# One attention and MLP layer on one core: a separate issue order for each of the two head groups, and row maxima taken with the mask on VectorE

## What was changed

The one list `order` becomes two lists, one for each group, and both are written anew. Three steps are split, so that the parts can stand apart: `q` and `k` (matmuls) from `qh` and `kh` (ScalarE's rounding), and `o` (the output projection) from `oa` (ScalarE's two squares) and `rc` (ScalarE's copy of the bank). The mask matmul, its two constants and the plain reduction go; every head of every unit is now masked and reduced by the custom operation of VectorE, one operation for each head.

```diff
-    order = ("v", "st", "mx", "nm", "vl", "st", "po", "pv", "norm", "mx", "st", "mx", "st", "mx", "q", "st", "mx", "ql",
-             "st", "po", "pv", "o", "mx", "st", "k", "mx", "kl", "st", "sqr", "xr", "po", "pv", "mx", "st", "mx", "st",
-             "po", "pv", "ln", "var", "mx", "st", "den", "mx", "rstd", "x", "y", "mx")
+    order = (("st", "st", "po", "mx", "st", "st", "v", "vl", "nm", "mx", "st", "mx", "st", "o", "q", "qh", "st",
+               "mx", "ql", "mx", "pv", "oa", "sqr", "po", "pv", "mx", "k", "kh", "st", "x", "mx", "mx", "st", "po",
+               "rc", "pv", "po", "kl", "mx", "mx", "ln", "st", "st", "den", "pv", "mx", "var", "mx", "rstd", "y"),
+             ("q", "mx", "nm", "st", "st", "po", "st", "st", "mx", "pv", "qh", "mx", "xr", "st", "st", "mx", "po",
+               "pv", "st", "ql", "mx", "po", "mx", "st", "k", "mx", "st", "mx", "kh", "st", "mx", "mx", "norm", "st",
+               "kl", "pv", "po", "ln", "pv", "mx", "den", "y", "mx"))
...
 # TensorE, max_unit
-                heads = max_units[x]
-                i, both = heads[0][1], len(heads) == 2
-                for m, (g, i, h) in enumerate(heads):
+                for m, (g, i, h) in enumerate(max_units[x]):
                     at = ((g * R + h) * NI + i) * P
                     width = max(256, (i + 1) * P)
                     last = mm(bank_max[x % 2][:, m * 256:m * 256 + width], qs[0:K3, par, at:at + P],
-                              ks[0:K3, par, g, 0:width], start=(m == 0), stop=not both)
-                if both:
-                    own_keys = bank_max[x % 2][:].rearrange("p (m n) -> p m n", m=2)[:, :, i * P:(i + 1) * P]
-                    last = mm(own_keys, pick[:], later[:], start=False, stop=True)
+                              ks[0:K3, par, g, 0:width], start=True, stop=True)
                 last.then_inc(s_sx, 1)
...
 # ScalarE
-            def first_norm_a(n):
+            def first_norm_squares(n):
                 wait(act, s_o, n + 1)
                 wait(act, s_x1, n)
                 A(sq_hi[:], bank_b[:], ACT.Square).then_inc(s_sq, 1)
                 A(sq[:], bank_b[:], ACT.Square).then_inc(s_sq, 1)
+
+            def first_norm_copy(n):
+                wait(act, s_o, n + 1)
+                wait(act, s_x1, n)
                 A(rc[:], bank_b[:], ACT.Copy).then_inc(s_rc, 1)
...
 # VectorE, max_unit
                 wait(dve, s_sx, NX * n + x + 1)
-                heads = max_units[x]
-                g, i, h = heads[0]
-                width = (i + 1) * P
-                at = (g * NI + i) * R + h
-                if len(heads) == 2:
-                    scores = bank_max[x % 2][:].rearrange("p (m n) -> p m n", m=2)[:, :, 0:width]
-                    V.tensor_reduce(mx[:, at:at + 2], scores, AX_X, ALU.max).then_inc(s_mx, 1)
-                else:
-                    V.memset(gate[:, x:x + 1], 0.0)
-                    scores = bank_max[x % 2][:, 0:width]
-                    V.tensor_tensor_reduce(scores, scores, max_mask[:, T - width:T], 1.0, LOWEST, ALU.add, ALU.max,
-                                           mx[:, at:at + 1]).then_inc(s_mx, 1)
+                V.memset(gate[:, x:x + 1], 0.0)
+                for m, (g, i, h) in enumerate(max_units[x]):
+                    width = (i + 1) * P
+                    scores = bank_max[x % 2][:, m * 256:m * 256 + width]
+                    at = (g * NI + i) * R + h
+                    last = V.tensor_tensor_reduce(scores, scores, max_mask[:, T - width:T], 1.0, LOWEST, ALU.add,
+                                                  ALU.max, mx[:, at:at + 1])
+                last.then_inc(s_mx, 1)
```

More of the change, by code:

```diff
@@ L27 @@
 F32R = mybir.dt.float32r
-BF16 = mybir.dt.bfloat16
 I32 = mybir.dt.int32
@@ L80, in build_layer @@
     PREP_WK = 1 + 2
-    PREP_MQ = PREP_WK + 2 + 3
+    PREP_MQ = PREP_WK + 2
     PREP_WVO = PREP_MQ + 2 + G + 2
@@ L109, in build_layer @@
     NKG = NK // G
-    order = ("v", "st", "mx", "nm", "vl", "st", "po", "pv", "norm", "mx", "st", "mx", "st", "mx", "q", "st", "mx", "ql",
-             "st", "po", "pv", "o", "mx", "st", "k", "mx", "kl", "st", "sqr", "xr", "po", "pv", "mx", "st", "mx", "st",
-             "po", "pv", "ln", "var", "mx", "st", "den", "mx", "rstd", "x", "y", "mx")
-    XL = order[order.index("nm"):].count("mx")
-    assert order.count("mx") == XG and order.count("st") == NKG and order.count("po") == order.count("pv") == NI
+    order = (("st", "st", "po", "mx", "st", "st", "v", "vl", "nm", "mx", "st", "mx", "st", "o", "q", "qh", "st",
[5 rows of a table added]
+    XL = XG - order[0][:order[0].index("nm")].count("mx")
+    assert sum(o.count("mx") for o in order) == NX and all(o.count("st") == NKG for o in order)
+    assert order[0][order[0].index("nm"):].count("mx") + order[1][:order[1].index("nm")].count("mx") == XG
+    assert all(o.count("po") == o.count("pv") == NI for o in order)
     with ExitStack() as ctx:
@@ L179, in build_layer @@
         eps_col = sb("eps_col", [P, 1])
-        pick = sb("pick", [P, P], BF16)
-        later = sb("later", [P, 2, P], BF16)
         gate = sb("gate", [P, NX + NP])
@@ L286, in steps @@
             for g in range(G):
-                sums = 0
-                for what in order:
+                seen = {"po": 0, "pv": 0}
+                for what in order[g]:
                     if what == "st":
@@ L292, in steps @@
                         nk += 1
[L293 to L297, removed]
+                    elif what in ("po", "pv"):
+                        seq.append((what, g * NI + seen[what]))
+                        seen[what] += 1
                     elif what in ("ln", "den", "y"):
@@ L307, in steps @@
                     elif what in ("v", "vl"):
-                        if g == 0 and left:
+                        if left:
                             seq.append((what, 1))
-                    elif what in ("q", "ql", "k", "kl"):
+                    elif what in ("q", "qh", "ql", "k", "kh", "kl"):
                         if left > g:
@@ L313, in steps @@
                     elif what == "x":
-                        if g == 0 and left == 2:
+                        if left == 2:
                             seq.append((what, 2))
                     elif what == "xr":
[L317 to L322, removed]
+                        seq.append((what, 0))
+                    elif before:
                         seq.append((what, -1))
@@ L844, in batch @@
                 for what, k in steps(before, left):
-                    if what == "o":
-                        first_norm_a(b - 1)
+                    if what == "oa":
+                        first_norm_squares(b - 1)
+                    elif what == "rc":
+                        first_norm_copy(b - 1)
                     elif what == "xr":
@@ L856, in batch @@
                         denominator(b, k)
-                    elif what == "q":
+                    elif what == "qh":
                         q_evac(b + k // G, k % G)
-                    elif what == "k":
+                    elif what == "kh":
                         k_evac(b + k // G, par if k // G == 2 else 1 - par, k % G)
@@ L928, in _ @@
             a_chunk(0, 1)
-            first_norm_a(NB - 1)
+            first_norm_squares(NB - 1)
+            first_norm_copy(NB - 1)
             a_round(0, 0)
@@ L1004, in _ @@
             split_weight(mq_hi[:], mq_lo[:], mq_f[:])
[L1005 to L1008, removed]
             assert count[0] == PREP_MQ
```

## The computation

```python
q = (x @ wq)                       # 8 heads of 128, 2 key/value groups of 4 heads
k = (x @ wk_down) @ wk_up          # latent size 32 per group
v = (x @ wv_down) @ wv_up
scores = einsum(q, k) * 128 ** -0.5
scores = where(causal, scores, lowest)
y = softmax(scores) @ v
x = layernorm(x + y @ wo)
h = silu((x @ w1.T) * s1) * ((x @ w2.T) * s2)      # 128 -> 512
h = gelu((h @ h1.T) * t1)                          # 512 -> 512
h = gelu((h @ h2.T) * t2)                          # 512 -> 512
out = layernorm(x + (h @ w3.T) * s3)               # 512 -> 128
```

## The kernel as it stood

| what | value |
| --- | --- |
| time, median of 3 executions | 974.73 us (974.59 to 975.46) |
| the profiled execution | 974.6 us, span 972.9 us |
| PE busy | 896.9 us (92%) |
| DVE (VectorE) busy | 651.8 us (67%) |
| ACT (ScalarE) busy | 561.4 us (58%) |
| POOL (GpSimd) busy | 292.4 us (30%) |
| chain that ended last | PE 47%, issue 25%, DVE 12%, POOL 11%, ACT 3% |

### Its profile

One profiled execution on the slowest core, in us unless ns is written; L12 is line 12 of the kernel. 1 busy time (PEld: TensorE's weight loads), 2 busy tenths in 40 slices (PEclk: granted clock), 3 DMA queues, 4 the chain that ended last, 5 costly groups with the idle time before them and its releaser, 6 DMA issues.

```text
span 972.9 us, 18005 instructions
## 1 busy us (share of the span) xinstructions
PE 896.9 (92%) x5186; PEld 587.2 (60%) x5186; DVE 651.8 (67%) x1825; ACT 561.4 (58%) x1005; POOL 292.4 (30%) x572
## 2 busy tenths in 40 slices
PE   5889899999999999999999788999999999999994
PEld 4535455555554555555554356777777777777773
DVE  3787966776667676767687135767666667676763
ACT  2134655565646555655556547666666666666662
POOL 1012323232323332332333322333333333333331
PEclk9588999999999999999999979999999999999997
DMA  5314223222322233222311000000000000000000
GB/s 156 106 42 115 50 57 89 67 59 57 81 71 68 47 76 77 66 52 68 85 48 46 2 1 1 11 12 11 11 11 11 11 11 11 11 11 11 11 12 22
DMA packets 30163, 42.89 MB, mean 44 GB/s; under 512 B 9648, under 2 KB 10800, under 8 KB 29872
## 3 DMA queue, kind: packets, MB, share of 16 engines
q1 hardware_dynamic: 28928, 42.05, 16.5%
q10 hardware_dynamic: 1200, 0.41, 0.2%
HBM read 12.54 MB, written 4.19 MB: 17 GB/s over the span
## 4 chain that ended last, share of the span: by engine, by line
PE 47%; issue 25%; DVE 12%; POOL 11%; ACT 3%; DMA 1%; POOLq 1%; SPq 1%; DVEq 0%; ACTq 0%
PE bank_max L570 7%; POOL qs L478 6%; PE bank_pv L612 5%; PE bank_pv L692 5%; PE bank_s L602 5%; PE bank_pv L693 4%; PE bank_pv L623 4%; PE bank_b L671 3%; POOL newton_t L474 2%; PE bank_a L503 2%; PE bank_a L504 2%; PE bank_a L505 2%; DVE mx L1042 2%; PE bank_a L529 2%; DVE mx L1038 1%
## 5 line engine op out<-in xcount | busy, mean ns | idle before, releaser
L837 ACT ACTIVATE probs<-bank_s 128x512 f32<-128x512 f32 (+1 forms) x352 | 187.2, 559 | 144.2 <-PE bank_s L602 140.9
L570 PE MATMUL bank_max<-ks,qs 96*128 96x256 f32 (+2 forms) x512 | 177.2, 389 | 39.0 <-DVE mx L1042 17.7
L1042 DVE CUSTOM_DVE_ANT_0 bank_max<-bank_max,max_mask 128x384 f32<-128x384 f32 (+1 forms) x256 | 157.5, 637 | 81.2 <-issue 79.2
L692 PE MATMUL bank_pv<-qs,h_hi 128*128 128x512 f32 x512 | 206.9, 404 | 2.3 <-POOL qs L478 0.9
L693 PE MATMUL bank_pv<-qs,h_hi 128*128 128x512 f32 x512 | 203.1, 397 | 0.0
L570 PEld LDWEIGHTS bank_max<-ks,qs 96*128 96x128 f32 x512 | 95.2, 198 | 132.9 <-DVE mx L1042 53.8
L602 PE MATMUL bank_s<-qs,ks 98*128 98x512 f32 (+1 forms) x352 | 145.0, 414 | 2.0 <-ACT probs L837 2.0
L441 POOL TENSOR_TENSOR gate<-mean_of 128x1 f32<-128x1 f32 x128 | 25.2, 197 | 374.8 <-ACT probs L837 374.8
L904 ACT ACTIVATE tmp<-bank_pv,sh 128x512 f32<-128x512 f32 x128 | 88.2, 689 | 76.1 <-PE bank_pv L693 54.5
L692 PEld LDWEIGHTS bank_pv<-qs,h_hi 128*128 128x128 f32 x512 | 97.1, 190 | 34.6 <-POOL qs L478 11.1
L693 PEld LDWEIGHTS bank_pv<-qs,h_hi 128*128 128x128 f32 x512 | 97.2, 190 | 21.8
(11 more groups left out here) (190 smaller groups left out, 1475.2 us busy)
## 6 DMA issues: line engine op xcount, KB each, us to landing
qs<-q_hi SPq DMA_DIRECT2D x252, 64.0 KB, 2.0
x_f<-xT_dram SPq DMA_DIRECT2D x32, 256.0 KB, 2.7
qs<-q_lo SPq DMA_DIRECT2D x128, 64.0 KB, 2.0
out_dram<-tmp SPq DMA_DIRECT2D x16, 256.0 KB, 2.0
qs<-nmT SPq DMA_DIRECT2D x64, 8.0 KB, 1.9
tmp<-h1T_dram SPq DMA_DIRECT2D x1, 1024.0 KB, 5.0
tmp<-h2T_dram SPq DMA_DIRECT2D x1, 1024.0 KB, 5.6
tmp<-wqT_dram SPq DMA_DIRECT2D x1, 512.0 KB, 3.4
```

What stands on the lines that cost most here:

```text
L570: last = mm(bank_max[x % 2][:, m * 256:m * 256 + width], qs[0:K3, par, at:at + P], ks[0:K3, par, g, 0:width], start=(m == 0), stop=not both)
L692: mm(dst, w_hi, m_hi, start=start, stop=False)
L837: A(probs_of(j)[:, h:h + n, :], bank_s[k % 2][:, 0:n * width_of[j]].rearrange("p (h t) -> p h t", h=n), ACT.Exp).then_inc(s_exp, 1)
L1042: V.tensor_tensor_reduce(scores, scores, max_mask[:, T - width:T], 1.0, LOWEST, ALU.add, ALU.max, mx[:, at:at + 1]).then_inc(s_mx, 1)
```

## Measured

Faster: a run takes 3.7% less time than it did.

The changed kernel took 938.67 us (937.25 to 940.1), against 974.66 us for the kernel before on the same chips: a ratio of 0.9631, 95% interval 0.9613 to 0.965. That is 36.0 us less, twice the 17.7 us that the prediction gave. Nearly all of it lies in the attention phase: in the profiled executions the first matmul that reads `h_hi`, an activation of the MLP phase, starts at 571.9 us before and at 537.9 us after, 34.0 us of their 34.5 us.

The account below looks back on a forecast made before the run. The prediction took TensorE to bound the attention phase, where the change acts. Mask matmuls -15 us, waiting won back -10 us and longer bank times +7 us gave -18 us: 957 us, range 930 to 980 us.

Parts of the forecast that it names:

- The term of the lists: Attention phase: new lists spread maxima between scores and value products, winning back about a third of TensorE's 32 us waiting, 10 us.
- that of the masked operations: Attention phase: VectorE's masked operations make two-head units hold their bank some 0.5 us longer, costing 7 us.
- TensorE bounds the attention phase and stands still until VectorE has reduced a bank of maxima: Attention phase: TensorE is busy about 93% and waits 25.3 us in 400 us for maxima, some 32 us over 16 batches.
- A mask matmul costs 0.12 us, 15 us in all: TensorE, attention: eight mask matmuls a batch removed, 0.12 us each for 256 columns, 0.9 us a batch, 15 us in all.
- VectorE's net 4 us a batch: Attention phase: VectorE loses 4.4 us of plain reductions a batch and gains 8.6 us, going from 71% to about 85%.
- At worst VectorE's 4 us a batch falls on the path: Opposite case, attention: TensorE waits about 2 us a batch more than it saves, 990 us at worst; slower given 0.24.
- The theory that the crowded boundary between the groups is relieved by the list of group 1 alone: Follow-up theory, boundary from group 0 to 1: group 0's new list alone brings at most a third, 963 us or more.

## Afterwards

### Why the prediction was right in direction and half the size

The prediction summed three terms: -15 us for the mask matmuls that go, -10 us of TensorE's waiting won back by the new lists, and +7 us because VectorE's masked operations hold a bank of maxima longer. Measured one after another: with the new lists and the old way to take the maxima the kernel went from 974.74 to 939.35 us (-35.4); with the mask matmuls then taken out, and VectorE reducing the two-head units without a mask, to 925.15 us (-14.2); with VectorE's masked operations put in, which makes the changed kernel, to 938.67 us (+13.5). **The main cause of the gain is the new order of the two lists. The move of the mask from TensorE to VectorE, which the change names beside it, is worth nothing that shows (-0.7 us) in the new order and costs 30 us in the old one (1005.15 us).** The term of the lists was 25 us too small and that of the masked operations 6.5 us; the two errors went opposite ways, so the sum missed by 18 us and not by 25.

- *TensorE bounds the attention phase and stands still until VectorE has reduced a bank of maxima, some 32 us over 16 batches.* Right. With the new lists and the old way to take maxima, its waits for them fell from 25.3 to 2.5 us in 400 us.
- *A mask matmul costs 0.12 us, 15 us in all.* Right: 14.2 us. The estimate was read from starts that lie 0.24 us apart and not from the 284 ns that the record gives as its length.
- *The new lists win back a third of the waiting, 10 us.* This is the step that failed. They won 35.4 us, because nearly all of the waiting went and not a third; the third was a guess with no row behind it. Over ten steady batches (a batch is the attention of one sequence) TensorE's idle time fell from 2.07 to 0.14 us a batch (the first two lines below: length less the first number behind the comma), 1.92 us of the 2.47 us by which a batch became shorter. The other 0.55 us lies in TensorE's busy time, whose ends are modelled, and is not explained.
- *VectorE's net 4 us a batch takes it from 71% to about 85% of the phase, and a unit of maxima for two heads holds its bank some 0.5 us longer, which costs 7 us.* Too much work and too small a price. With the same lists, VectorE's busy time is 22.1 us a batch without the masked operations and 23.4 us with them (the last two lines), 1.3 us more; in the changed kernel it is 79%. The cost is 13.5 us, and the length of the operations is not its reason, as the next paragraph shows.
- *At worst VectorE's 4 us a batch falls on the path, about 2 us a batch more than is saved, 990 us.* Over 16 batches 2 us make 32 us, so the time by these terms is about 1007 us and not 990 us. The old list with the masked operations did take 1005.15 us, with waits for maxima of 40.1 us in 400 us and a granted clock of 0.95 in place of 1.00; how much each adds was not taken apart. The price of work on an engine off the bound depends on the order around it.

Ten steady batches of four kernels: the kernel before, the new lists with maxima as before, the new lists with no mask, the changed kernel (from and to, length; then PE, PEld, DVE, ACT, POOL busy, the granted clock, DMA share and GB/s):

```profile
156.25:475.62 319.37, 298.70 (x2181) 167.40 (x2179) 224.49 (x771) 186.10 (x360) 100.50 (x190) 1.00 0.27 67
152.25:446.92 294.67, 293.24 (x2182) 171.76 (x2181) 220.56 (x771) 186.99 (x360) 103.24 (x191) 1.00 0.30 73
147.90:433.00 285.10, 283.62 (x2101) 164.70 (x2101) 220.64 (x770) 186.72 (x360) 103.06 (x191) 1.00 0.31 75
153.30:449.70 296.40, 288.51 (x2103) 166.53 (x2102) 233.97 (x1091) 187.16 (x360) 102.98 (x191) 0.99 0.30 73
```

A masked two-head unit in the timeline of the changed kernel's VectorE:

```profile
130.53 0.43 DVE L1031 CUSTOM_DVE_ANT_0 bank_max<-bank_max,max_mask 128x256 f32<-128x256 f32 x1
130.55 0.06 DVE L1026 MEMSET gate<- 128x1 f32 x1
130.87 0.14 DVE L1031 DVE_READ_ACCUMULATOR2_ANT mx<- 128x1 f32 x1
130.87 0.47 DVE L1031 CUSTOM_DVE_ANT_0 bank_max<-bank_max,max_mask 128x256 f32<-128x256 f32 x1
131.25 0.14 DVE L1031 DVE_READ_ACCUMULATOR2_ANT mx<- 128x1 f32 x1
```

The records overlap: each result is read before its operation has ended on the record, and the second operation starts with the first one's read. The unit takes 0.86 us, against 0.69 us for the plain reduction of two such heads: 0.17 us more, and not 0.5 us.

**Where VectorE's 13.5 us lie.** Not in the length of the operations: the changed kernel's short batches take 28.5 us, as long as those of the kernel with no mask on either engine (28.4 to 28.6 us). Most of them lie in its other batches, 30.0 to 30.3 us. From 125 us on, where the batches run evenly, seven of them are 1.6 us too long each, 11 us together. (The two profiled executions differ by 15.4 us; 5.4 us of that stand ahead of 125 us, and what makes them was not followed.) The extra time starts at one place. The timeline of VectorE in the changed kernel (idle before, and releaser, in brackets):

```profile
180.99 0.14 DVE L1031 DVE_READ_ACCUMULATOR2_ANT mx<- 128x1 f32 x1
182.81 0.06 DVE L1026 MEMSET gate<- 128x1 f32 x1 [1.68 <-PE bank_max L564]
...
243.02 0.06 DVE L1026 MEMSET gate<- 128x1 f32 x1 [1.66 <-PE bank_max L564]
...
301.54 0.06 DVE L1026 MEMSET gate<- 128x1 f32 x1 [1.59 <-PE bank_max L564]
...
362.01 0.06 DVE L1026 MEMSET gate<- 128x1 f32 x1 [1.83 <-PE bank_max L564]
...
420.49 0.06 DVE L1026 MEMSET gate<- 128x1 f32 x1 [1.53 <-PE bank_max L564]
```

VectorE stands 1.5 to 1.8 us every 58 to 61 us, that is once in two batches, and a turn of the loop that the program runs holds two batches. The releaser named is not the cause: ahead of the first of these stands, the matmul of the maxima had started at 180.13 us and is half a microsecond long. What does come at that place is instructions. The DMA queues of the changed kernel in the 8 us around the stand at 301.54 us, 296 to 304 us, and in the 52 us behind it (packets, MB, share):

```profile
q14 instruction: 3, 0.02, 1.3%
...
q14 instruction: 2, 0.02, 0.1%
```

In 100 to 500 us this queue has 33 packets in the changed kernel, 30 in the kernel with the masked operations in the old list, and 5 to 7 in the kernel before and in the two with the new lists and no masked operations for two heads. The view does not say which engine the queue serves; that it is VectorE is read from the time of the packets and from VectorE's branch. The trace records that branch, which closes a turn of the loop, among the sequencer's steps. In the changed kernel the next recorded step of the sequencer starts 2.8 to 3.1 us behind it in every turn (branch at 298.55 us, next step at 301.4 us); in the kernel before and in the two others it starts 0.3 us behind it. A turn records 305 instructions of VectorE in the changed kernel and 241 in those three. The Trainium skill (Runtime: NRT & Kernel Launch, "Instruction fetch mechanics") says that an engine holds two pages of its instructions, and that a taken branch to a page it does not hold must fetch that page before it can go on. The trace agrees in so far as the stand follows a branch, with 1.5 to 1.8 us a turn; what the engine holds no run here shows.

TensorE then stands for the late maxima, and sometimes its clock falls too. TensorE's timeline in the changed kernel, two such turns:

```profile
243.87 0.50 PE L564 MATMUL bank_max<-ks,qs 96*128 96x256 f32 x2 [1.29 <-DVE mx L1031]
...
244.92 1.88 PE L662 MATMUL bank_b<-ys,wvo 128*128 128x512 f32 x4
...
302.40 0.51 PE L564 MATMUL bank_max<-ks,qs 96*128 96x256 f32 x2 [1.22 <-DVE mx L1031]
...
303.67 3.33 PE L662 MATMUL bank_b<-ys,wvo 128*128 128x512 f32 x4
```

and the windows of 2 us behind the second (PE, PEld, DVE, ACT, POOL busy, then the granted clock):

```profile
302.00:304.00 2.00, 1.60 (x6) 1.39 (x7) 1.72 (x11) 0.60 (x1) 0.14 (x2) 0.79 0.74 250
304.00:306.00 2.00, 2.00 (x3) 0.68 (x3) 1.09 (x9) 0.00 (x0) 0.63 (x2) 0.50 0.05 12
```

After a stand of 1.29 us the same four matmuls took 1.88 us; after one of 1.22 us they took 3.33 us, at a granted clock of 0.50, the lower of the two levels (1.2 GHz). Of the seven long batches five end in such a stand and the other two (183 to 213 us and 302 to 332 us) begin at the lower clock behind one. The Trainium skill (TensorE: Matmul & The Clock Gate, Part 1) says that the gate knows these two levels alone and throttles an engine that has been idle; here equal stands did and did not throttle it.

That the fetching of instructions is the cause is read from the traces: the stand comes in every kernel with the masked operations (the changed one; the same with ScalarE's split steps put back together, 1.5 to 1.6 us; the old list, 1.9 to 2.1 us once in two batches), always behind the branch, and in none of the kernels without them. No run changed the length of the loop alone, so that its length brings the stand is argued and not shown.

**What in the lists brings the gain** is settled in part. It is not the splitting of ScalarE's steps (with them put back together the changed kernel took 938.87 us). Moving the first norm's product, 0.69 us of VectorE's work, away from the boundary between the groups shortened a batch by 0.7 us of the 2.5 us. The new list of group 0 alone brought the kernel with mask matmuls to 953.8 us, that of group 1 (with an early rounding of the next input) to 970.0 us, both to 939.35 us. The theory that the crowded boundary between the groups is relieved by the list of group 1 alone has fallen: it put the kernel with the list of group 0 alone at 963 us or more. Which moves make the rest stays open.

### What to carry to other kernels

When the order of work changes, let the forecast's range reach to the bound engine's waits as a whole: here the new order alone took 25.3 us of them in 400 us down to 2.5. Price each part of a mixed change alone, in the order in which it will run; the same swap of units was worth -0.7 us in one order and +30 us in another. When a looped kernel's engine gets more instructions, look at the instruction queue's packets and for a stand that comes back once a turn of the loop.

### What was not expected of the hardware

- With 305 recorded instructions of VectorE a turn of the loop in place of 241 there came instruction packets in every turn, and with them a stand of 1.5 to 1.8 us behind the loop's branch, which the timeline puts down to a matmul long done.
- TensorE's clock fell to 0.50 after one stand of 1.22 us and stayed at 1.00 after another of 1.29 us. With the masked operations in the old list the mean was 0.95 over 400 us.
- The lengths of VectorE's masked operations for the two-head units and of their reads add up to 8.4 us a batch, 8 x (0.318 + 0.446) + 16 x 0.141, in place of 4.4 us for the plain reductions. Since their records overlap, VectorE was busy only 1.3 us a batch more, and the batches without a stand took 28.5 us with them and without them.
